# Layer 3 attention: a score product between two projections, denominators through ScalarE and GpSimd; root step and product order

### What does this kernel compute?

```python
def _layernorm(x, axis=-1, eps=1e-05):          # in every layer
    ...
    return (x - m) / jnp.sqrt(v + eps)

def cross_attn(x, context, Wq, Wk, Wv):         # layer 1
    ...
    score = jax.nn.softmax(energy / np.sqrt(DK), axis=-1)
    return jnp.einsum('bqk,bkd->bqd', score, V)

# layer 3: 16 heads of width 8, padded keys masked
sim = jnp.einsum('bqhd,bkhd->bhqk', q, k) / jnp.sqrt(jnp.float32(D_H))
sim = jnp.where(mask, neg_inf, sim)
attn = jax.nn.softmax(sim, axis=-1)
out = jnp.einsum('bhqk,bkhd->bqhd', attn, v)

# layer 3 feed-forward: eight experts, each with a norm of its own
normed = (res - mu) * jax.lax.rsqrt(var + LN_EPS)
```

### What was edited?

Layer 3's attention: the score product of place 2 is issued ahead of the value projection instead of behind it. ScalarE copies the denominators from bank 1 to a tile `den`, and the last score product waits for that copy rather than for the reciprocal. The reciprocal is computed in two halves, in the last step of a block and in the first step of the next, and GpSimd multiplies it into the output. Layer 1: the loops over the two halves of the partitions and over the 12 chunks of keys change places. The inverse root: two steps of higher order take the place of three Newton steps.

```diff
 def rsqrt(v, chain, out, var, eps, w):
-    v.tensor_scalar(half, var, eps, -0.5, ALU.add, ALU.mult)
+    v.tensor_scalar(near, var, eps, -0.75, ALU.add, ALU.mult)
+    v.tensor_scalar(far, var, eps, -2.0 / 9.0, ALU.add, ALU.mult)
...
-    for _ in range(3):
-        chain(v.tensor_tensor(y2, out, out, ALU.mult))
-        chain(v.tensor_tensor(tt, y2, half, ALU.mult))
-        chain(v.scalar_tensor_tensor(out=out, in0=tt, scalar=1.5, in1=out, op0=ALU.add, op1=ALU.mult))
+    chain(v.tensor_tensor(y2, out, out, ALU.mult))
+    chain(v.tensor_tensor(tt, y2, near, ALU.mult))
+    chain(v.scalar_tensor_tensor(out=out, in0=tt, scalar=2.25, in1=out, op0=ALU.add, op1=ALU.mult))
+    chain(v.tensor_tensor(y2, out, out, ALU.mult))
+    chain(v.tensor_tensor(tt, y2, far, ALU.mult))
+    chain(v.scalar_tensor_tensor(out=y2, in0=tt, scalar=5.0 / 3.0, in1=tt, op0=ALU.add, op1=ALU.mult))
+    chain(v.scalar_tensor_tensor(out=out, in0=y2, scalar=1.25, in1=out, op0=ALU.add, op1=ALU.mult))
...
-                        for par in range(2):
-                            for k in range(CHUNKS):
+                        for k in range(CHUNKS):
+                            for par in range(2):
...
                                 if weighs:
-                                    pe.wait_ge(inv_in, n // SETS)
+                                    pe.wait_ge(den_in, n // SETS)
...
+                    if now:
+                        rows((2,))
                     if late or g >= 2 and more:
...
                     if now:
-                        rows((2, 3))
+                        rows((3,))
...
+                    if g == SETS - 1 and live(known, 2 * SETS - 1, GROUPS):
+                        act.wait_ge(den_ps, n // SETS)
...
+                        act.copy(den[:, :, :].rearrange("p g q -> p (g q)"), PS[:, SIDE, 0:SET_ROWS]
+                                 ).then_inc(den_in, 1)
...
+                    if x == 0 and live(known, 2 * SETS, GROUPS):
+                        g.wait_ge(inv_in, (n - SETS) // SETS * 2)
+                        settle(g, self.passed)
+                        on = OC[:, bass.ds((n - UNROLL) // SETS, 1), :, :].rearrange("p b g q -> p (b g) q")
+                        g.tensor_tensor(on, on, inv[:, :, :], ALU.mult).then_inc(on_in, 1)
...
-                        v.reciprocal(inv[:, :, :].rearrange("p g q -> p (g q)"), PS[:, SIDE, 0:SET_ROWS]
-                                     ).then_inc(inv_in, 1)
+                    if now:
+                        tops((3,))
+                    half = {SETS - 1: 0, 0: 1}.get(g)
+                    if half is not None and live(known, 2 * SETS - 1 + half, GROUPS):
+                        v.wait_ge(den_in, (n - half) // SETS)
...
+                        v.reciprocal(inv[:, some, :], den[:, some, :]).then_inc(inv_in, 1)
                     if now:
-                        tops((3, 4, 5))
-                    if weighs:
...
-                        v.tensor_tensor(on, on, inv[:, :, :], ALU.mult).then_inc(on_in, 1)
+                        tops((4, 5))
```

More of the change, by code:

```diff
@@ L141, in rsqrt @@
 def rsqrt(v, chain, out, var, eps, w):
-    ve, half, y2, tt = w[0], w[1], w[2], w[3]
-    v.tensor_scalar(half, var, eps, -0.5, ALU.add, ALU.mult)
+    near, far, ve, y2, tt = (w[k] for k in range(5))
+    v.tensor_scalar(near, var, eps, -0.75, ALU.add, ALU.mult)
+    v.tensor_scalar(far, var, eps, -2.0 / 9.0, ALU.add, ALU.mult)
     chain(v.tensor_scalar(ve, var, eps, None, ALU.add))
@@ L163, in layer_norm @@
     chain(last)
-    rsqrt(v, chain, rstd[:, :], mv[:, :, 1], eps, [work[:, k, :] for k in range(4)])
+    rsqrt(v, chain, rstd[:, :], mv[:, :, 1], eps, [work[:, k, :] for k in range(5)])
     for t in range(PAIRS):
@@ L178, in norm_scratch @@
         return (self.sb(ctx, "stats", [128, PAIRS, 6]), self.sb(ctx, "mv", [128, PAIRS, 2]),
-                self.sb(ctx, "rstd", [128, PAIRS]), self.sb(ctx, "nwork", [128, 4, PAIRS]))
+                self.sb(ctx, "rstd", [128, PAIRS]), self.sb(ctx, "nwork", [128, 5, PAIRS]))
     def setup(self):
@@ L628, in _ @@
                 v.sem_inc(g_ready, 1)
-                per_expert = 19 if final else 1
+                per_expert = 17 if final else 1
                 done = chain.n
@@ L659, in experts @@
                             chain(last)
-                            rsqrt(v, chain, rstd[:, :], mv[:, :, 1], 1e-6, [work[:, k, :] for k in range(4)])
+                            rsqrt(v, chain, rstd[:, :], mv[:, :, 1], 1e-6, [work[:, k, :] for k in range(5)])
                             chain(v.tensor_tensor(gscale[:, :], rstd[:, :],
@@ L1887, in attend_sets @@
             SEL = self.sb(ctx, "SEL", [128, SETS, QUAD])
-            inv = self.sb(ctx, "inv", [128, SETS, TOK])
+            den, inv = (self.sb(ctx, n, [128, SETS, TOK]) for n in ("den", "inv"))
             kh, kl = ([self.sb(ctx, f"{n}{s}", [128, KEYS], F32R) for s in range(2)] for n in ("kh", "kl"))
@@ L1915, in attend_sets @@
                  "maskb_in"))
-            (k_ps, kh_in, kl_in, v_ps, vh_in, den_ps, inv_in, on_in, qb_in, sr_ps, top_in, hi_in, negs_in, t_ps, m_in,
+            (k_ps, kh_in, kl_in, v_ps, vh_in, den_ps, den_in, inv_in, on_in, qb_in, sr_ps, top_in, hi_in, negs_in, t_ps, m_in,
              st_ps, p_in, o_ps, o_in) = (self.sem(ctx, n) for n in (
-                 "k_ps", "kh_in", "kl_in", "v_ps", "vh_in", "den_ps", "inv_in", "on_in", "qb_in", "sr_ps", "top_in",
+                 "k_ps", "kh_in", "kl_in", "v_ps", "vh_in", "den_ps", "den_in", "inv_in", "on_in", "qb_in", "sr_ps", "top_in",
                  "hi_in", "negs_in", "t_ps", "m_in", "st_ps", "p_in", "o_ps", "o_in"))
@@ L2187, in one @@
                         high_keys(act, b + 1, 1 - u // SETS, g, SIDE)
+                    if g == SETS - 1 and live(known, 2 * SETS - 1, GROUPS):
+                        act.wait_ge(den_ps, n // SETS)
+                        if known is None or known >= 3 * SETS - 1:
+                            act.wait_ge(inv_in, (n - SETS) // SETS * 2)
+                        act.copy(den[:, :, :].rearrange("p g q -> p (g q)"), PS[:, SIDE, 0:SET_ROWS]
+                                 ).then_inc(den_in, 1)
                     if g >= 2 and more:
@@ L2245, in one @@
                         block_queries(b + 1, 1 - u // SETS, x)
+                    if x == 0 and live(known, 2 * SETS, GROUPS):
[3 more added lines that the diff above has]
+                        g.tensor_tensor(on, on, inv[:, :, :], ALU.mult).then_inc(on_in, 1)
                 run_steps(g, GROUPS, LAG, UNROLL, one, peeled=1)
+                g.wait_ge(on_in, BATCH)
             @block.vector
@@ L2310, in one @@
                         low_keys(b + 1, 1 - u // SETS, g, SIDE)
-                    weighs = g == SETS - 1 and live(known, 2 * SETS - 1, GROUPS)
-                    if weighs:
-                        v.wait_ge(den_ps, n // SETS)
-                        if known is None or known >= 3 * SETS - 1:
+                    if now:
[3 more added lines that the diff above has]
+                        v.wait_ge(den_in, (n - half) // SETS)
+                        if half == 0 and (known is None or known >= 3 * SETS - 1):
                             v.wait_ge(on_in, (n - SETS) // SETS)
-                        v.reciprocal(inv[:, :, :].rearrange("p g q -> p (g q)"), PS[:, SIDE, 0:SET_ROWS]
-                                     ).then_inc(inv_in, 1)
+                        some = slice(SETS // 2 * half, SETS // 2 * half + SETS // 2)
+                        v.reciprocal(inv[:, some, :], den[:, some, :]).then_inc(inv_in, 1)
                     if now:
-                        tops((3, 4, 5))
[L2320 to L2323, removed]
-                        v.tensor_tensor(on, on, inv[:, :, :], ALU.mult).then_inc(on_in, 1)
+                        tops((4, 5))
                     if now:
@@ L2336, in _ @@
                 run_steps(v, GROUPS, LAG, UNROLL, one, peeled=1)
-                v.wait_ge(on_in, BATCH)
     def join_sets(self, OC, cout, WOS):
```

### What did one profiled run look like?

The page is one execution under the profiler, slowest core; times in us unless marked ns, Lnnn a source line. Parts: engine busy times, 40 slices in busy tenths (PEclk is TensorE's granted clock), DMA queues, the critical chain, the costliest instruction groups (busy, mean ns, idle before and its releaser), DMA issues. The chain is left out here.

```text
span 1813.0 us, 39748 instructions
## 1 busy us (share of the span) xinstructions
PE 1532.6 (85%) x15246; PEld 1294.2 (71%) x15246; DVE 1252.1 (69%) x2561; ACT 835.3 (46%) x1241; POOL 319.5 (18%) x437
## 2 busy tenths in 40 slices
PE   3997397465899999999999998579999999887895
PEld 2896276345799999999999995237666666665795
DVE  5313643586688888888888882367777777674688
ACT  1432132042566666666666651235555555542332
POOL 0110000001333333333343400030000000000230
PEclk8898699666999999999999999779999999998898
DMA  2112589010111111111111100055534535430210
GB/s 46 35 35 79 123 213 209 0 35 1 58 45 35 35 34 34 53 49 34 34 34 34 34 0 3 3 123 116 139 96 113 136 95 118 115 77 5 68 35 22
DMA packets 93075, 115.83 MB, mean 64 GB/s; under 512 B 12337, under 2 KB 78306, under 8 KB 92962
## 3 DMA queue, kind: packets, MB, share of 16 engines
q1 hardware_dynamic: 92962, 114.19, 25.0%
HBM read 76.35 MB, written 0.46 MB: 42 GB/s over the span
## 5 line engine op out<-in xcount | busy, mean ns | idle before, releaser
L2297 DVE TENSOR_REDUCE l3att_parts<-PS 112x1 f32<-112x500 f32 x384 | 241.2, 669 | 99.8 <-PE PS L2049 99.3
L1728 ACT CAST l2att_PT<-PS 125x512 fp32r<-125x512 f32 x336 | 175.3, 594 | 221.1 <-PE PS L1667 221.1
L1768 DVE TENSOR_REDUCE l2att_neg<-PS 128x1 f32<-128x1500 f32 x112 | 192.7, 1720 | 78.1 <-PE PS L1660 78.1
L1774 DVE TENSOR_TENSOR l2att_PT<-PS,l2att_PT 125x512 fp32r<-125x512 f32 x336 | 210.1, 680 | 1.5 <-ACT l2att_PT L1728 1.5
L2174 ACT ACTIVATE l3att_P<-PS 125x1344 f32<-125x1344 f32 x128 | 165.3, 1291 | 80.4 <-PE PS L2068 80.4
L2049 PE MATMUL PS<-l3att_KS,l3att_QB 97*112 97x500 f32 x384 | 153.3, 454 | 36.5 <-DVE l3att_inv L2316 16.1
L1667 PEld LDWEIGHTS PS<-all_ident,l_P 128*125 128x125 f32 x1344 | 163.5, 187 | 15.1 <-DVE l_P L1782 6.5
L1737 ACT ACTIVATE l_P<-PS,l2att_neg 128x1500 f32<-128x1500 f32 x112 | 171.3, 1530 | 5.4 <-DVE l2att_neg L1768 5.4
L1699 PE MATMUL PS<-l2att_PT,l_cc 125*128 125x256 f32 x576 | 170.5, 296 | 0.0
L1667 PE MATMUL PS<-all_ident,l_P 128*125 128x128 f32 x1344 | 165.4, 273 | 4.8 <-DVE l_P L1782 4.8
L1701 PE MATMUL PS<-l2att_PT,l_cc 125*128 125x256 f32 x576 | 162.5, 282 | 0.0
(11 more groups left out here) (518 smaller groups left out, 2916.1 us busy)
## 6 DMA issues: line engine op xcount, KB each, us to landing
l3att_KS<-l3att_kh SPq DMA_DIRECT2D x128, 187.5 KB, 3.9
l_QP<-in_ctxT SPq DMA_DIRECT2D x8, 1500.0 KB, 11.9
l_cT<-in_ctxT SPq DMA_DIRECT2D x16, 750.0 KB
l_c<-in_ctx SPq DMA_DIRECT2D x16, 750.0 KB
l3att_cT<-in_ctxT SPq DMA_DIRECT2D x16, 750.0 KB, 4.4
l3att_KS<-l3att_kl SPq DMA_DIRECT2D x64, 187.5 KB, 3.9
l_QP<-in_ctx SPq DMA_DIRECT2D x8, 1344.0 KB
l0f_w<-in_L_ffn_W SPq DMA_DIRECT2D x16, 256.0 KB, 3.1
```

What stands on the lines that cost most here:

```text
L1728: act.copy(PT[:, 4 * g:4 * g + 4, PLACE[u1], 0, :], PS[0:CHUNK, 3 * s1 + g, :].rearrange("k (c r) -> k c r", r=128)).then_inc(hi_in, 1)
L1768: v.tensor_reduce(neg[:, s:s + 1], E, XY_AXES, ALU.max, negate=True).then_inc(top_in, 1)
L1774: v.tensor_tensor(PT[:, 4 * g:4 * g + 4, at, 1, :], PS[0:CHUNK, 3 * s1 + g, :].rearrange("k (c r) -> k c r", r=128), PT[:, 4 * g:4 * g + 4 ...
L2297: v.tensor_reduce(parts[:, u % 2, half, i:i + 1], PS[0:HROWS, PLACES[p], 0:BANK_KEYS], X_AXIS, ALU.max, negate=True).then_inc(top_in, 1)
```

### What were the times without the change?

| | |
|---|---|
| median of the runs | 1803.65 us |
| profiled execution: its own time, its span | 1814.89 us, 1813.0 us |
| mean granted TensorE clock | 0.925 |
| TensorE products, busy | 1532.6 us (85%) |
| VectorE, busy | 1252.1 us (69%) |
| ScalarE, busy | 835.3 us (46%) |
| GpSimd, busy | 319.5 us (18%) |
| one block of layer 3's attention (1417 to 1444 us): TensorE, VectorE, ScalarE, GpSimd busy | 24.82, 21.02, 14.54, 2.23 us of 27.00 |
| layer 1's pair loop (220 to 330 us): TensorE busy, share of the DMA engines | 85.56 us of 110.00, 0.79 |

### Did it help?

Run time went down by 2.6%.

The changed kernel takes 1758.06 us (median of four runs, 1752.74 to 1762.81) against 1803.14 us before: the ratio is 0.9744 with a 95% interval of 0.9723 to 0.9766, so it is 45 us faster by the medians. The forecast was 29 us, which leaves the time at the very edge of the range. The two profiled executions differ by more, 1813.0 against 1751.0 us; part of that difference is an accident of the first of them, told at the end, and the medians count.

A forecast was written before the change was run, and what follows sets the result against it. TensorE was taken to set the pace in the layer 3 loop, held up by VectorE in short waits. The terms summed as 15 + 7 - 1 + 4 + 4 = 29 us, so 1775 us, range 1758 to 1792.

The forecast's parts named there:

- TensorE sets the pace and VectorE's short waits are the prize: Layer 3 loop: TensorE is busy nearly all of each four-step block (27 us), and VectorE holds it up in short waits.
- The last score product's wait for the reciprocal: Every fourth step of layer 3's loop: TensorE waits until the reciprocal has read the denominators; 15 of 16.1 us gained.
- The third score product ahead of the value projection: Layer 3 loop: fills the wait for exponentials (about 5 us), brings low key halves forward (some 6 us); 7 of 11 kept.
- The keys' part: Layer 3 loop: earlier third maximum removes the 0.25 us wait for low key halves in about two steps a block, some 6 us.
- The exponentials' part: Layer 3, a block's fourth step: the early score fills TensorE's 0.34 us wait for the exponentials, 16 times, about 5 us.
- Layer 1, 4 us: Layer 1: TensorE already waits 2.37 us for a load, so most of the saving becomes longer wait; 4 us over eight pairs.
- The halved product of layer 1: Layer 1: alternating between the two partition halves, 48 products that take 5.08 us would take about 2.6.
- The root step: Inverse root: loses two links of 0.17 us, gains one instruction; about 0.2 us in some 20 places, 4 us.
- The hand-over at the loop's end: End of layer 3's loop: the change adds a hand-over that costs 1 us.
- The strongest way to the other side: Layer 3: half reciprocal delays next maxima 1.8 us in each of 16 blocks, 29 us; layer 1 gives nothing: 1808 us.

### Why was the prediction right in direction and too small?

The main cause of the 45 us is that TensorE waits less in the loop of layer 3's attention. A block of four steps went from 27.40 to 25.05 us, and the stage, from its own norm to the next stage's, from 486 us (as two kernels with the old loop have it, 485.9 and 486.9) to 451.4: 35 us. TensorE's granted clock in these blocks was 1.00 before and after, so they did not gain by the clock. The third score product ahead of the value projection, alone, made the kernel 25.4 us faster; the new way of the denominators, alone, 17.9 us. They share a part: both shorten the same wait, that of a block's last score product for the reciprocal of the denominators.

- **TensorE sets the pace and VectorE's short waits are the prize.** Right. With the score early alone VectorE did the same work as before, and the kernel gained 25.4 us.
- **The last score product's wait for the reciprocal, 15 of 16.1 us.** Right in mechanism, a little small: with the denominators copied out by ScalarE, the reciprocal halved and the product on GpSimd, and nothing else changed, the gain is 17.9 us, all in a block's fourth step (7.67 to 6.36 us). From start to start the wait was 1.33 us in each of 15 blocks, 20 us, where the idle time said 16.1. ScalarE's copy alone, with reciprocal and product left on VectorE, gave 7.6 us, because TensorE then waited for the row maxima instead: 0.54 us of idle time at the start of the next block.
- **The third score product ahead of the value projection, counted as 5 us for TensorE's wait for the exponentials and 6 us for its wait for the low halves of the keys, of which 7 were kept.** This is the term that failed. On top of the denominators the early score is worth 17 us (35 less 17.9), not 7. The keys' part was undersized: the forecast took away a wait of 0.25 us in two steps of a block, but the second and third steps each lost 0.47 to 0.49 us, about 14 us over 15 blocks, where 6 stood. The 0.25 us was read from the matmul row's idle time, which starts only where the row before, recorded with 0.48 us, ends, though the next product could have started 0.23 us after the last one's start, as it now does; the two starts were 0.74 us apart, so the wait was 0.51 us. The weight load's row in the same timeline had said so, "0.54 <-issue". The Trainium skill, Perfetto Trace Analysis, section "Summary: the profiler window per engine type", says that TensorE's recorded end is an estimate and not an observed one. No run here shows where a product truly ends; the rows show that products recorded with 0.39 to 0.48 us now start 0.23 us apart.
- **The exponentials' part, 5 us for TensorE's 0.34 us wait in a block's fourth step.** Wrong the other way: beyond the denominators' gain the fourth step lost only 0.09 us (6.36 to 6.27), 1 to 2 us in all. The score filled the gap, but the projection still starts when the exponentials are done, and its copy by ScalarE then makes the next turned scores wait. The timeline after shows that chain:

```profile
1386.64 0.95 PEld L1995 LDWEIGHTS PS<-l3att_wv,l3att_cT 128*125 128x125 f32 x8 [0.20 <-ACT l3att_P L2180]
...
1387.82 0.59 ACT L2151 COPY l3att_VS<-PS 125x512 f32<-125x512 f32 x1 [0.99 <-PE PS L1995]
...
1388.46 0.29 PEld L2072 LDWEIGHTS PS<-l3att_QB,l3att_KS 99*125 99x125 f32 x2 [0.21 <-ACT l3att_VS L2151]
```

- **Layer 1, 4 us, with most of the halved product returned as a longer wait.** The size fits, as far as it can be told: the exchange of the loops alone gave 4 us, with an interval that includes zero. The mechanism is shown only in part: in the profiled execution the products' sum fell by 18.8 us, and the waits for the loads took back 3.6 and 3.3 us of it. The forecast missed that after waits of 3.0 to 3.5 us the products ran at a lower granted clock. In the kernel after, five of the eight groups, four of them behind such waits, took 5.14 to 5.39 us, about as long as the products one after another had at full clock. One of them, and its first 1.12 us in the windows (the last three figures are the granted clock, the DMA share and GB/s), which ran at 0.50, the lower of TensorE's two levels (1.2 of 2.4 GHz):

```profile
273.88 5.25 PE L879 MATMUL PS<-l_QP,l1c_PT 125*64 125x128 f32 x48 [3.46 <-DMA l_QP<-in_ctx]
```

```profile
273.88:275.00 1.12, 1.12 (x11) 1.12 (x12) 0.00 (x0) 1.12 (x1) 0.00 (x0) 0.50 0.99 298
```

The Trainium skill, TensorE: Matmul & The Clock Gate, section "HAM oscillation — how this bites in real kernels", describes bursts of products between waits for DMA that start at the lower clock each time; the trace agrees for the groups behind the longer waits, 2.84 us at 1.00 and 5.25 us that began at 0.50.

- **The halved product of layer 1, 2.6 us instead of 5.08.** Near the 2.84 us measured, but in part by luck. The forecast set 0.24 us for each of layer 1's alternating scores against 0.45 us for a lone score product of layer 3. That 0.45 is a recorded length, and two such products start 0.23 us apart when nothing holds them, so the comparison did not show what alternating gains. In the traces the two halves' score records start 0.01 us apart and the next two 0.42 us later, while single fp32 records of layer 3's key projection start 0.42 us apart: the factor of two was there, but not in the rows that were compared.
- **The root step, 4 us from 0.2 us in 20 places.** The size fits: 4 us alone, from zero to 9 by the interval. A root got shorter by 0.33 us, not 0.2, and not all of them stand on the path: layer 3's experts, with eight of them, lost 0.8 us.
- **The hand-over at the loop's end, 1 us the other way.** Not measured by itself.
- **The strongest way to the other side, VectorE late for the maxima by 1.8 us a block.** It did not come with the halved reciprocal: a block's first step, which has the second half and low keys, takes 6.04 us as before (with the denominators alone 0.1 us more in every second block). It is a real mechanism: with ScalarE's copy alone, and the whole reciprocal on VectorE, TensorE waited for those maxima and that step took 6.61 to 7.04 us in most blocks.

The two parts of layer 3 together, layer 1's order and the root step add up to 35 + 4 + 4 = 43 us of 45.

### What carries over to other kernels?

Read a wait on TensorE from the start of one product to the start of the next, and from the weight loads' row, not from the idle time behind a pipelined matmul: here that hid half of a wait that came back in two steps of every block. Moving one product ahead of work that stands in line behind another engine can be worth more than the engine work one takes away, because everything that hangs on its result moves with it; of two changes that shorten the same wait, count the wait once. And a product that gets shorter in a loop that waits for loads gives little: the wait grows, and a longer wait can cost the clock.

### What did the runs show of the hardware?

Products to the two halves of the partitions, issued in turn, ran together: 24 of them (48 records) in 2.84 us instead of 5.08 at full clock, a factor of 1.8. The Trainium skill, TensorEngine Tiling (Array Packing), section "Key Properties", says that different tiles can load weights and multiply in parallel; the trace agrees, as the records of the two halves start 0.01 to 0.04 us apart.

A reciprocal of half the columns takes 0.84 us, more than half of the 1.55 us for all.

The profiled execution of the kernel before had pauses in TensorE that no other engine explains, between 1567 and 1596 us; two of them, from its timeline:

```profile
1576.82 0.48 PE L2049 MATMUL PS<-l3att_KS,l3att_QB 97*112 97x500 f32 x1 [1.68 <-issue]
...
1585.44 0.71 PE L2049 MATMUL PS<-l3att_KS,l3att_QB 97*112 97x500 f32 x2 [1.90 <-issue]
```

With the lower granted clock after them (0.83 from 1580 to 1600 us) its layer 3 attention took 496.4 us, 10 more than in two other kernels with the same loop; in their profiles at most one such pause, of 0.5 us, is seen. Their cause stays open. Subtracting two spans would have credited the change with these 10 us.
